# Seven matrix products for eight in Q, K, V and up, projections woven into attention, and a feed-forward in one pass

**Trace summary.** The page is one execution under the profiler, slowest core; times in us unless marked ns, Lnnn a source line. Parts: engine busy times, 40 slices in busy tenths (PEclk is TensorE's granted clock), DMA queues, the critical chain, the costliest instruction groups (busy, mean ns, idle before and its releaser), DMA issues.

```text
span 4553.5 us, 44969 instructions; the slowest of 8 cores (4500.3 to 4553.5 us)
## 1 busy us (share of the span) xinstructions
PE 3181.8 (70%) x17408; PEld 1532.7 (34%) x17408; DVE 1122.6 (25%) x2124; ACT 695.5 (15%) x1215; POOL 80.9 (2%) x110
## 2 busy tenths in 40 slices
PE   4997996969934270625177918889769489887595
PEld 2443443434412140313144403334324234333242
DVE  3214113232100000000002282342431223433413
ACT  2001002020033270525175000000000000000000
POOL 0000000000000000000000000000000000000000
PEclk9998997979967695868598958999989799998797
DMA  7564747646499999999920124433536343344253
GB/s 109 87 117 78 133 86 120 120 73 124 79 126 132 129 122 121 137 123 130 145 70 1 28 60 142 140 111 120 139 74 143 88 155 115 111 138 121 68 135 92
DMA packets 586654, 494.77 MB, mean 109 GB/s; under 512 B 335312, under 2 KB 564688, under 8 KB 580304
## 3 DMA queue, kind: packets, MB, share of 16 engines
q0 software_dynamic: 92064, 206.58, 34.2%
q1 hardware_dynamic: 494384, 285.32, 23.3%
HBM read 652.30 MB, written 146.80 MB: 175 GB/s over the span
## 4 chain that ended last, share of the span: by engine, by line
PE 57%; DMA 13%; another core or an unknown queue 11%; DVE 10%; ACT 5%; issue 3%; DVEq 0%; ACTq 0%; POOL 0%; SPq 0%; POOLq 0%
PE ps L345 25%; PE ps L450 16%; PE ps L466 10%; DMA ring<-w3bf 6%; ACT pt L500 5%; PE ps L403 4%; PE ps L386 3%; DMA kt<-kv_k 2%; DVE sb_st L529 2%; DMA xg<-x_all 2%; DMA ring<-wkT 1%; DVE bfs L627 1%; DVE hid L628 1%; DVE hid L629 1%
## 5 line engine op out<-in xcount | busy, mean ns | idle before, releaser
L450 PE MATMUL ps<-tT,ring 128*128 128x512 bf16 x4096 | 951.6, 391 | 187.6 <-DMA ring<-w3bf 117.3
L403 PE MATMUL ps<-vb,pt 128*128 128x129 bf16 x4096 | 337.4, 228 | 641.0 <-DMA vb<-kv_v 518.8
L450 PEld LDWEIGHTS ps<-tT,ring 128*128 128x128 bf16 x4096 | 408.9, 100 | 709.3 <-issue 259.2
L500 ACT ACTIVATE pt<-ps 128x1024 bf16<-128x1024 f32 x512 | 509.9, 1023 | 697.8 <-PE ps L386 690.7
L345 PE MATMUL ps<-xnT,ring 128*128 128x512 bf16 x2560 | 561.7, 383 | 21.8 <-DMA ring<-wkT 21.8
L403 PEld LDWEIGHTS ps<-vb,pt 128*128 128x128 bf16 x4096 | 261.2, 101 | 865.7 <-issue 861.6
L466 PE MATMUL ps<-hid,ring 128*128 128x512 bf16 x2048 | 451.3, 381 | 109.9 <-DVEq L653 109.9
L345 PE MATMUL ps<-ring,xnT 128*128 128x512 bf16 x2048 | 442.7, 379 | 0.0
L345 PEld LDWEIGHTS ps<-xnT,ring 128*128 128x128 bf16 x2560 | 252.3, 99 | 330.1 <-issue 34.0
L386 PE MATMUL ps<-qT,kt 128*128 128x512 bf16 x1024 | 323.6, 402 | 25.4 <-DMA kt<-kv_k 23.9
L466 PEld LDWEIGHTS ps<-hid,ring 128*128 128x128 bf16 x2048 | 199.1, 98 | 348.0 <-issue 115.9
(11 more groups left out here) (55 smaller groups left out, 1328.7 us busy)
## 6 DMA issues: line engine op xcount, KB each, us to landing
ring<-w1bf SPq DMA_DIRECT2D x32, 2048.0 KB, 12.4
ring<-w3bf SPq DMA_DIRECT2D x32, 2048.0 KB, 10.2
ring<-w2bf SPq DMA_DIRECT2D x32, 2048.0 KB, 13.2
ring<-wkT POOLq DMA_DIRECT2D x16, 2048.0 KB, 20.2
ring<-wvT POOLq DMA_DIRECT2D x16, 2048.0 KB, 17.6
w1bf<-w1T POOLq DMA_DIRECT2D x8, 4096.0 KB, 79.2
w3bf<-w3T POOLq DMA_DIRECT2D x8, 4096.0 KB, 70.0
w2bf<-w2T POOLq DMA_DIRECT2D x8, 4096.0 KB, 78.3
```

Of the source, the lines that this page charges most:

```text
L403: last = e.matmul(pv_place(s), m_pt[t % 2][:, s * 128:(s + 1) * 128], m_vb[h % 2][:, t * VW:(t + 1) * VW], start=(t == 0 and s % 2 == 0), ...
L450: last = e.matmul(bank(2 * w + n % 2), wslot(c0 + 2 * blk + w, kj)[:, gg * 128:(gg + 1) * 128], m_tT[:, kj * SP + tc * TC:kj * SP + (tc + ...
L500: e.activation(m_pt[n % 2][:, :], ps[n % 2][:, :], AF.Exp, bias=EXP_SHIFT, scale=EXP_SCALE).then_inc(s_exp, 1)
```

**Timings so far.**

| what | value |
|---|---|
| measured time, median of 3 | 4681.03 us (4562.55 to 4734.98) |
| profiled execution, slowest core | 4553.5 us; its cores span 4500.3 to 4553.5 us |
| PE busy | 3181.8 us, 70% of the span, 17,408 matmuls |
| DVE busy | 1122.6 us, 25% |
| ACT busy | 695.5 us, 15% |
| chain that ended last | PE 57%, DMA 13%, another core or an unknown queue 11%, DVE 10%, ACT 5% |
| HBM read, written | 652.30 MB, 146.80 MB |

**Task.**

```python
def reference(x, wq, bq, wk, bk, wv, bv, wo, bo, W1, W2, W3):   # x: 2 x 4096 x 2048, f32
    def attn(z):                       # 16 heads of 128; weights 2048 x 2048
        q, k, v = z @ wq.T + bq, z @ wk.T + bk, z @ wv.T + bv
        a = _ring_attention(split(q), split(k), split(v))    # softmax(q k^T / sqrt(128)) v
        return merge(a) @ wo.T + bo
    def ffn(z):                        # W1, W3: 8192 x 2048; W2: 2048 x 8192
        hidden = silu(z @ W1.T) * (z @ W3.T)
        return fwht(hidden) @ W2.T     # Walsh-Hadamard transform over the 8192 features
    x = x + _layernorm(attn(_layernorm(x)))
    x = x + _layernorm(ffn(_layernorm(x)))
    return x
```

**Change tried.** The program is written anew. Q, K, V and the up and gate products split each matrix into 2 x 2 blocks and form the four output blocks from seven block products (P1 to P7) of sums and differences of blocks: `weight_sums`, `up_sums` and `token_sums` on DVE make the operands; ACT copies three intermediate sums out of PSUM (`keep`) while later products go on accumulating in the same bank; DVE adds the final ones (`total`). For K of the last quarter and for Q, this work (14 blocks of 56 matmuls) is woven into the first 14 heads, two matmuls for each key tile. P times V has a V tile as the stationary operand and P as 2 x 512 moving columns, so the attention output is already transposed; the sums of P's rows are made by additions of tiles on DVE (`pair`, `fold`) and a few one-column matmuls. V and K are stored per head in rows of whole tiles. The feed-forward takes all 1,024 tokens in one pass over the weights, which are loaded from f32 with conversion on the way; four of the six butterfly levels stay in SBUF on DVE, and the last two are moved to W2, whose blocks DVE combines (`combine`). Transposes of the next quarter run inside the projections.

```diff
--- before.py
+++ after.py
+    JOINS = ("P6", "P5", "P3", "P4")
...
+                    def product(p, which, b):
+                        for kj in range(8):
+                            if kind == "v":
+                                c0 = (2 * part + which) * 128
+                                left = token_part(p, xb, T, kj, c0, 128)
+                                right = weight_part(p, raw[z], Sw[z], kj, 256, 0)
+                                dst = bank(b)[:, 0:256]
+                            else:
+                                left = weight_part(p, raw[z], Sw[z], kj, 128, 4096 * which)
+                                right = token_part(p, xb, T, kj, 0, 512)
+                                dst = bank(b)
+                            last = e.matmul(dst, left, right, start=(p in ("P1", "P2", "P7") and kj == 0), stop=(kj == 7),
+                                            skip_group_check=p in JOINS)
+                        last.then_inc(s_mm, 1)
+
...
+                    for w in range(2):
+                        if d > 0:
+                            e.wait_ge(s_cp, CP * (d - 1) + 7 + w)
+                        product("P1", w, 2 * w)
+                    for w in range(2):
+                        if d > 0:
+                            e.wait_ge(s_ev, EV * (d - 1) + 5 + w)
+                        product("P2", w, 2 * w + 1)
...
+                    for w in range(2):
+                        e.wait_ge(s_ev, EV * d + 1 + w)
+                        product("P7", w, 2 * w + 1)
+                    for w in range(2):
+                        e.wait_ge(s_cp, CP * d + 3 + w)
+                        product("P5", w, 2 * w)
+                    k = d - FIRST[POS[n]] - 2
+                    if n < 3 and 0 <= k < 8:
+                        x_transposes(8 * (n + 1) + k)
+                    e.wait_ge(s_S, 4 * c + 4)
...
+                def woven(b, t):
+
+                    step, part = divmod(t, 4)
+                    if step == 5:
+                        return
+                    k = step if step < 5 else step - 1
+                    p = ORDER[k]
+                    if part == 0:
...
+                    for kj in (2 * part, 2 * part + 1):
+                        last = e.matmul(dst, weight_part(p, rw, sw, kj, 128, 0), token_part(p, XB[1], T, kj, 0, 512),
+                                        start=(p in ("P1", "P2", "P7") and kj == 0), stop=(kj == 7),
+                                            skip_group_check=p in JOINS)
+                    if part == 3:
...
+                scores(0)
+                for m in range(NH * TAU):
+                    h, t = divmod(m, TAU)
+                    if m + 1 < NH * TAU:
+                        scores(m + 1)
+                    if h < NB:
+                        woven(h, t)
...
+                    e.wait_ge(s_exp, m + 1)
+                    for hh in range(2):
+                        last = e.matmul(bank(4 + hh), VB[h % 2][:, t * 128:(t + 1) * 128], P[m % 4][:, hh * 512:(hh + 1) * 512],
+                                        start=(t == 0), stop=(t == TAU - 1))
+                    last.then_inc(s_pv, 1)
...
+                    e.wait_ge(s_ur[f % 3], 16 * (f // 3 + 1))
+                    if f > 0:
+                        e.wait_ge(s_us, 4 * (f - 1) + 3)
+                    up_product(f, "P1", 0, 0)
+                    if f > 0:
+                        e.wait_ge(s_uh, 4 * (f - 1) + 3)
+                    up_product(f, "P1", 1, 2)
+                    for w in range(2):
+                        if f > 0:
+                            e.wait_ge(s_ua, 6 * (f - 1) + 5 + w)
...
+                    def keep(which, j, p, b):
+
+                        e.wait_ge(s_mm, PM * d + p + which + 1)
+                        if d > 0:
+                            e.wait_ge(s_ev, EV * (d - 1) + (1, 5, 3)[j] + which)
+                        e.copy(sc[which][j][:, 0:width], bank(b)[:, 0:width]).then_inc(s_cp, 1)
...
+                    if m >= 4:
+                        e.wait_ge(s_pv, m - 3)
+                        e.wait_ge(s_pair, (m - 4) // 2 + 1)
+                    e.activation(P[m % 4][:, :], ps[m % 2][:, :], AF.Exp, bias=EXP_SHIFT, scale=EXP_SCALE).then_inc(s_exp, 1)
...
+                def weight_sums(c):
+                    n, kind, i = CHUNKS[c]
+                    z, nb = c % 2, 1 if kind == "v" else 2
+                    if c >= 2:
+                        chunk_done(e, c - 2)
+                    raw_ready(e, c)
+                    a = raw[z].ap().rearrange("p (b q n) -> p b q n", b=nb, q=4)
+                    s = Sw[z].ap().rearrange("p (b q n) -> p b q n", b=nb, q=4)
+                    e.tensor_tensor(s[:, :, 0, :], a[:, :, 2, :], a[:, :, 3, :], ALU.add).then_inc(s_S, 1)
+                    e.wait_ge(s_S, 4 * c + 1)
+                    e.tensor_tensor(s[:, :, 1, :], s[:, :, 0, :], a[:, :, 0, :], ALU.subtract).then_inc(s_S, 1)
+                    e.tensor_tensor(s[:, :, 2, :], a[:, :, 0, :], a[:, :, 2, :], ALU.subtract).then_inc(s_S, 1)
+                    e.wait_ge(s_S, 4 * c + 2)
+                    e.tensor_tensor(s[:, :, 3, :], a[:, :, 1, :], s[:, :, 1, :], ALU.subtract).then_inc(s_S, 1)
+
...
+                    def total(which, j, p):
+
+                        e.wait_ge(s_mm, PM * d + p + which + 1)
+                        k = (0, 2, 1)[j]
+                        e.wait_ge(s_cp, CP * d + (1, 5, 3)[j] + which)
+                        src, kept = bank(2 * which + 1)[:, 0:width], sc[which][k][:, 0:width]
...
+                            dst = stg[c % 2][:, (2 * which + second) * SP + far:(2 * which + second) * SP + far + 512]
+                            bias = sb_bcol[:, 16 + h:17 + h]
...
+                        e.scalar_tensor_tensor(dst, src, bias, kept, ALU.add, ALU.add).then_inc(s_ev, 1)
...
+                    def pair(dst, i):
+                        m = h * TAU + 2 * i
+                        e.wait_ge(s_exp, m + 2)
+                        e.wait_ge(s_tree, tree[0])
+                        e.tensor_tensor(dst[:, :], P[m % 4][:, :], P[(m + 1) % 4][:, :], ALU.add).then_inc(s_pair, 1)
...
+                def butterflies(w):
+                    for sa, sb, sp, need, made_by in moves[w]:
+                        e.wait_ge(s_he, 4 * made_by + 4)
+                        if max(need, bf[0] - 2) > 0:
+                            e.wait_ge(s_bf, max(need, bf[0] - 2))
+                        a, b, t = hslot[sa][:, :], hslot[sb][:, :], hslot[sp][:, :]
+                        e.tensor_tensor(t, a, b, ALU.subtract).then_inc(s_bf, 1)
+                        e.tensor_tensor(a, a, b, ALU.add).then_inc(s_bf, 1)
...
+                def combine(u):
+                    rw, cm = draw[u % 2], comb[u % 2]
+                    e.wait_ge(s_dr[u % 2], 16 * (u // 2 + 1))
+                    w = [rw[:, q * 2048:(q + 1) * 2048] for q in range(4)]
+                    c = [cm[:, q * 2048:(q + 1) * 2048] for q in range(4)]
+                    e.tensor_tensor(c[0], w[0], w[1], ALU.add).then_inc(s_cb, 1)
+                    e.tensor_tensor(c[1], w[0], w[1], ALU.subtract).then_inc(s_cb, 1)
```

More of the change, by code:

```diff
@@ L20, with pair_blocks, butterfly_plan @@
 SP = 1024
-NJ = D // 128
-NG = 4
-NGH = HF // 128
 TAU = SB // 128
-NT = SP // 128
-TC = 512
-NTC = SP // TC
 EXP_SHIFT = -12.0
 EXP_SCALE = float(1.0 / np.sqrt(DH))
+EPS = 1e-5
 KB = 1024
[L31 to L45, removed]
+CHUNKS = ([(n, kind, i) for n in range(3) for kind in "kv" for i in range(4)]
+          + [(3, "v", i) for i in range(4)] + [(3, "qk", 0)])
+NC = len(CHUNKS)
+DUOS = [(c, i) for c, (n, kind, x) in enumerate(CHUNKS) for i in range(2 if kind == "v" else 1)]
+ND = len(DUOS)
+FIRST = [min(d for d in range(ND) if DUOS[d][0] == c) for c in range(NC)]
+LAST = [max(d for d in range(ND) if DUOS[d][0] == c) for c in range(NC)]
+POS = [min(c for c in range(NC) if CHUNKS[c][0] == n) for n in range(4)]
+GROUP = [1, 2, 3, 0]
+PM, CP, EV = 14, 8, 6
+NB = 14
+NF = 32
+FM = 14
+def pair_blocks(w, half):
+    n = w.shape[0] // (2 * half)
+    t = w.T.reshape(2, 8, 128, n, 2, half).transpose(3, 2, 4, 0, 1, 5)
+    return np.ascontiguousarray(t.reshape(n, 128, 32 * half))
+def butterfly_plan():
+    plan, waiting, done = [], [], {}
+    for w in range(NF + 8):
+        f = w - 2
+        if 0 <= f < NF:
+            q, p = divmod(f, 8)
+            for o in (1, 2, 4, 8):
+                if (2 * p + 2) % (2 * o) == 0:
+                    base = 2 * p + 2 - 2 * o
+                    waiting += [(q, o, base + k) for k in range(o)]
+        now, waiting = waiting[:5], waiting[5:]
+        plan.append(now)
+        if w >= NF + 1:
+            plan[-1] = now + waiting
+            break
+    return plan
 def build_program():
@@ L89, in build_program @@
[L89 to L96, removed]
@@ L116, in bank @@
         return ps[b // 2][:, (b % 2) * 512:(b % 2) * 512 + 512]
[L118 to L140, removed]
+    ORDER = ("P1", "P2", "P6", "P7", "P5", "P3", "P4")
```

(242 more changed lines are left out.)

1267 lines of the change are left out of this document (811 added, 456 removed).

**Predicted.** The prediction took TensorE to set the time before and after: about 2,780 us of matmuls, plus terms for norms, exp, output projection, waits, loads, joints and the end, gave 3,170 us, between 3,020 and 3,400.

**Effect.** The kernel now needs 31.0% less time.

The kernel after takes 3168.65 us (median of 4; 3143.03 to 3417.27), the kernel before, measured beside it, 4625.26 us: a ratio of 0.6902 (95% interval 0.682 to 0.6983), faster. The profiled execution fell from 4553.5 to 3141.5 us, by 1412 us. In 1053 of these TensorE no longer stands idle (4553.5 - 3181.8 = 1372 us before, 3141.5 - 2822.3 = 319 us after), and in 359 it is no longer busy.

What follows compares the result with a forecast made beforehand.

Steps and rivals of the forecast that it cites:

- Short rows of V: Attention heads before: V's short rows make P times V wait 518.8 us for V, while the clock was 0.77.
- whole-tile rows and projections woven between the tiles: Heads after: these fill the wait for V; a key tile then needs 1.33 us of matmuls, above the exp's 1.02 us.
- Waits for weights went with the halved traffic: Up: the 187.6 us it waited for weights go because weight traffic is halved.
- Seven products for eight: Q, K, V and up/gate: seven eighths of the matmuls, 4,608 to 4,032 and 4,096 to 3,584.
- 19 of 26 us: Up rounds: VectorE's 18 additions of 1,024 columns and ten of 512 take 19 of 26 us; fits, some waits.
- TensorE's matmuls: Whole kernel after: 12,510 matmuls of 512 columns, in place of 13,670, need about 2,780 us.
- first norms: First quarter's norms: 60 us added to TensorE's matmul time.
- waits of the rounds: Waits between products and their evacuation: 120 us, from 77 rounds of about 1.5 us.
- heads against the exp: Attention: 40 us added where a head runs against the exp.
- output projection: Around the output projection: 30 us added.
- loads and joints: Whole kernel: 50 us added for loads and 60 us at the joints of stages.
- the end: End of the kernel: 30 us added.

**Why the prediction was right, and where its reasons were not.**

The forecast was 3170 us within 3020 to 3400, faster; 3168.65 was measured. The direction and the size were right: TensorE sets the time of the kernel after (busy 2822.3 of 3141.5 us), and most of its waits go. It did not set the time before, as the prediction had it: in the heads it was busy 553 of 1208 us, the DMA engines 86%. Of the reasons given one was wrong and one is not shown, and some terms missed in both directions. That forecast and median lie within 2 us is luck. So is, as far as the reason goes, that the wait for V went: the step that ended it, the conversions leaving the heads, is not in the prediction.

**The main cause.** The largest part of the gain that a run measured by itself is that the f32-to-bf16 conversions of the feed-forward weights no longer run through the DMA engines while the heads need K and V. The queue that carries them took 73.5% of the 16 engines' time in 1208 us of heads. With seven eighths of them left out of the kernel before, the heads took 696 us and the kernel 4044.66 in place of 4548.48 us; put back into the kernel after, they lengthened the heads from 754 to 1396 us and the kernel from 3143.03 to 3763.69 us. By its code the change can do without them because one pass over the weights needs each only once, converted on its way into SBUF.

**Short rows of V: wrong.** The prediction laid the 518.8 us that P times V waited for V to V's 256-byte rows. With V alone in rows of 8,256 bytes the kernel before took 4573.98 us beside 4548.48, and still waited 470 us; the DMA engines were busy 1042 us in the heads (their share times the length), as against 1039. Nor do whole-tile rows and projections woven between the tiles fill the wait by themselves: the kernel after has both, and with the conversions put back its heads took 1396 us. The trace of the kernel before pointed to this: the software queue, which carries the conversions, had six times the DMA time of the queue that loads K and V. The Trainium skill (DMA: Bandwidth & Descriptors, Queues, rings and completion order) says that each DMA engine takes turns between the queues that have work, packet by packet. No run here shows the turns themselves; what the traces show is that K's load took 52.0 us to land beside the conversions and 5.6 us with seven eighths of them left out.

**Waits for weights went with the halved traffic: not shown.** The prediction laid the 187.6 us that up waited for weights to reading them twice. With the same bytes read twice, but W1 and W3 side by side in each buffer, these waits, 32 in all, fell to about 79 us, nearly all at the passes' starts, and the kernel before took 4405.67 us beside 4565.21. Of three buffers two had been in use at once, so W3's load (10.2 us) started when W1's last group had ended, about 7 us ahead of need. The kernel after also keeps both in one buffer; up waits for no weights there. Which of the two ended its waits is open: with 1,024 tokens to a weight W3's load would have about 14 us (an estimate, twice the 7 us), so half the traffic might have done it too.

**Seven products for eight: right, at full price in up and in part elsewhere.** The prediction counted seven eighths of the matmuls in Q, K, V and up. Computing one of the seven products twice, 1,088 matmuls more, added 181 us to the kernel after: 108 of 110 in up, 65 of 100 in the Q, K, V rounds, 8 of 24 in the heads. VectorE's sums and additions hide: TensorE was busy 807.56 of 809 us in up, VectorE 518.26 (64%; the forecast had 19 of 26 us). An up round takes 24.17 us for its 112 matmuls and 0.86 us for the Hadamard product, as the chain that ended last shows:

```profile
2040.56 24.17 PE ps L769 x112
2065.59 24.17 PE ps L769 x112
```

That is 0.2158 us a matmul at a granted clock of 0.99, nearly always the 2.4 GHz level. The Trainium skill (TensorE: Matmul & The Clock Gate, Wait — 56ns, not 53.3ns?) gives 215.7 ns for 512 columns at that level, and the trace agrees.

**The sum.** Its terms missed on both sides and nearly cancelled (us):

| term | forecast | measured |
|---|---|---|
| TensorE's matmuls | 2,780 | 2,822 busy |
| first norms | 60 | 60 idle |
| waits of the rounds | 120 | 37 (36 in Q, K, V; 1 in up) |
| heads against the exp | 40 | 90 idle (775 - 685), 42 of it waiting for P |
| output projection | 30 | 21 |
| loads and joints | 110 | 37 (down stage) |
| the end | 30 | 74 idle of 121 |

In the heads TensorE waited 42.2 us for the exp's tile P, close to the forecast; another 26.9 us, for which it had no term, the woven blocks waited until VectorE had read the row sums from the bank of PSUM that both use. The stretch from the last scores to the first up shrank from 282 to 164 us, where about 140 was forecast.

At the end eight row blocks are normalised one after another, and the last six each wait 11 to 12 us for a load that is issued only when the block before is finished; the chain there:

```profile
3103.89 11.96 DMA yb<-yd
3121.39 11.14 DMA yb<-yd
```

**What stays open.** Conversions (504 us in the kernel before), seven products (181 in the kernel after) and the ring's order (124 in the feed-forward before) were each measured alone, in different surroundings, so they do not add up strictly. The remaining 600 us or so of the 1412 were only read from the traces: the waits for the norms of x and of the feed-forward's input fell from 277 to 76 us, the wait for the butterflies at each pass's end (109.9) to 22.4 for W2's combination, and a matmul of 512 columns takes 0.226 us of busy time on average (2822.3/12,510) where it took 0.233 (3181.8/13,670). Weaving Q and K into the heads was not run alone; an estimate: its 784 matmuls need 169 us at 0.2158 us each, and the heads that hold them took 754 us, 58 more than the 696 of the kernel before with seven eighths of the conversions left out, so some 110 us were hidden.

**What to carry to other kernels.**

When a load is waited for, look first at what else has the DMA engines: multiply each queue's share by the stretch's length before changing the shape of the load that is late. With the engines 86% busy, longer rows gained nothing over the whole kernel; taking the other queue's work away shortened the stage from 1208 to 696 us. When two weights are used together, put them side by side in each buffer, or the ring holds one buffer fewer than it seems. Seven products for eight pay their full price where the other engines' sums fit beside the matmuls, and part of it where they don't.

**What the runs showed of the hardware.**

- The granted clock was lower in heads where TensorE idled more. In the heads of the kernel before, with TensorE busy 553 of 1208 us, it was 0.75, a mix of the 1.2 and 2.4 GHz levels; with seven eighths of the conversions left out 0.94 (544 of 696 us); in the kernel after 0.94 (673 of 753 us), and 0.74 with the conversions put back (688 of 1396 us).
- Rows of 256 bytes cost little here: K's and V's queue took 151 us of all engines (12.5% of 1208) in the heads, and 135 us (11.8% of 1145) with V in whole rows, though its packets fell from 18,480 to 4,422. With short rows and seven eighths of the conversions left out it took 132 us (19.0% of 696). The Trainium skill (DMA: Bandwidth & Descriptors, Specifications) names 512 bytes as the least for full rate; the most that the traces allow for the short rows here is the 16 us between 151 and 135.
- A small store can land late behind a busy queue: that of a head's inverse row sums, 4 KB, took 37.2 us (median) beside the conversions and 1.6 us without, and the load that brings them back 11.9 and 4.7 us; VectorE's waits for it made 401 us.
